# A rare body of the first graph layer written as an engine loop instead of 54 unrolled rounds

## The chip, the cores and the metric

The kernel runs as one program on all 8 cores of a Trainium2 chip. Each core computes one of the 8 batch elements and exchanges nothing with the others. A core has TensorE (matmuls into the accumulation memory `ps`, eight banks), VectorE, ScalarE, GpSimd and SyncE; each engine reads its own list of instructions, and they meet through semaphores. The metric is the device time of one execution, that of the slowest core, in microseconds.

## The reference

Four graph layers follow each other on x (8 x 1024 nodes x 64 features), each applied to the layer norm of x, clipped at zero, and added back to it. Only the first matters here. H is the 1024 x 64 incidence matrix of nodes and hyperedges.

```python
h = x @ W
alpha = softmax(where(H.T > 0, leaky_relu(h @ a_node, 0.2), NEG))
agg = einsum('ben,bnf->bef', alpha, h)                     # one row per hyperedge
beta = sigmoid((h @ a_gn)[:, None, :] + (agg @ a_ge)[:, :, None])
all_he = elu(beta * h + (1.0 - beta) * agg)                # one row per (hyperedge, node)
coefs1 = softmax(where(H > 0, se, NEG))                    # se: a score of each hyperedge
g = einsum('bne,benf->bnf', coefs1, all_he)                # sum over a node's hyperedges
industry = einsum('nm,bmf->bnf', adj / deg, x @ W_ind)
out = softmax-weighted mean of industry and g
```

## The kernel before

The 1024 nodes lie in 8 tiles of 128. In the sum for g only the hyperedges that a node belongs to count, so the kernel numbers them per node (`rank`) and works slot by slot: slot k of a node is its k-th hyperedge. Ten slots (`SLOTS`) are done for every node. For tile t, `gathered(t)` on TensorE (line 589) fetches the ten rows of `agg` by multiplying the selection matrices `sel` with `G`, which holds the rows split into three bf16 parts (30 matmuls, two banks); VectorE forms `dd` (line 911, h minus agg), GpSimd multiplies by `beta` (line 480), VectorE makes `zz` (line 919), ScalarE takes the exponential into `ee` (line 749), VectorE finishes the elu (line 925), GpSimd weighs (line 487), and `summed(tt)` on TensorE adds the ten slots of two tiles, and the tile `extra`, by transposing matmuls (line 648). Between these stand the products with the adjacency matrix (`neighbours`, line 282), whose result VectorE turns into `indT` at line 1013, and the degrees of the nodes: VectorE takes their reciprocal at line 999, TensorE spreads it over the partitions at line 633 (8 matmuls in fp32, two passes each, so 16 in the trace), ScalarE copies it to `rdegT` (line 764).

A node with more than ten hyperedges needs further slots. The largest count of any node is found in the kernel itself and written to `flags`. TensorE, ScalarE and VectorE each load it into a register (`more_flag`, lines 363 to 365) and, further on, run a rare body if it is over 10 (`if_more`, line 359; its `If` at line 360 compiles to a compare and branch). With these inputs no node has more than ten: the flag is not over 10 and all three engines jump over their body. The rare body adds the slots 11 to 64 to `extra`, one after the other, in 54 rounds that Python writes out: `more_tensor` gathers for all eight tiles, `more_scalar` takes two exponentials, `more_vector` does the rest.

Each engine's order is the order of the code. On TensorE the branch stands behind `neighbours(5)` and `unread(3, 6)`, three matmuls whose result nobody reads (line 183, six passes), and ahead of `gathered(5)`, line 633, `neighbours(6)` and `(7)` and `summed(0)`. On VectorE it stands behind the reciprocal (line 999) and ahead of the memset of `more` (line 1005), which tells TensorE that `extra` is final, and of lines 1007, 925, 911 and 919 and then `indT`. On ScalarE it stands behind `slot_exp(2)` and ahead of line 764. At the very end of the program there is another `If` (line 1993) over the body of a fallback, likewise not taken, on these three engines and on SyncE.

Semaphores of a layer are cleared together at its end (`retire_semaphores`), which is why waits in the layer count up (`i + 1`, `2 * i + 2`).

Of the kernel before, what the change touches and what calls it, by code (L numbers as in the profile page):

```python
# [13 lines left out]
E = 64  # L14
P = 128
# [70 lines left out]
def gnn_stack(nc, x, adj_t, adj_n, w0, w1, out):  # L86
# [3 lines left out]
    def sb(name, shape, dt=fp32, scope=life):  # L90
        return scope.enter_context(nc.sbuf_tensor(name, shape, dt))
# [13 lines left out]
    with life:  # L105
# [173 lines left out]
        def adjacency_product(dst, src, q):  # L279

            for par in range(2):
# [24 lines left out]
        mrow = sb("mrow", [1, 2, E], scope=l0)  # L306
        more = sb("more", [1, 1], scope=l0)
        hW, hWi = sb("hW", [P, T, F + 1], scope=l0), sb("hWi", [P, T, F], scope=l0)
        alT = sb("alT", [P, TT, P], scope=l0)
# [27 lines left out]
                        "b2 ind ind_out ind_pre ind_tanh gT pre tanh_g dif dif_tanh mixed back added stats")  # L337
        m_ = sems("more", "own chosen gathered small exp_small z exp_z done")
        ln0 = sems("ln0", LN)
# [23 lines left out]
        def more_flag(eng):  # L363
            eng.wait_ge(k_["flags"], 1)
            return eng.value_load(flags[0:1, 0:1])

        def more_tensor(eng):
            for i in range(E - SLOTS):
                eng.wait_ge(m_["chosen"], i + 1)
                for tt in range(TT):  # L370
                    for par in range(2):
                        for j in range(3):
                            mm = nc.tensor.matmul(got_more(par)[:, tt, :], selx[half(par), columns_of(tt)],
                                                  G[half(par), j, :], start=j == 0, stop=j == 2)
                mm.then_inc(m_["gathered"], 1)

        def more_scalar(eng):
            for i in range(E - SLOTS):
                eng.wait_ge(m_["small"], 2 * i + 2)
                nc.scalar.activation(xs2[:, :, :], xs2[:, :, :], ACT.Exp).then_inc(m_["exp_small"], 1)  # L380
                eng.wait_ge(m_["z"], 2 * i + 2)
                nc.scalar.activation(xe[:, :, :], xz[:, :, :], ACT.Exp, bias=neg_one[:, :]).then_inc(m_["exp_z"], 1)

        def more_vector(eng):
            st = Steps(eng, m_["own"])

            def per_f(col):
                return col[:, :].unsqueeze(2).to_broadcast([P, T, F])
            for i in range(E - SLOTS):
                k = SLOTS + i  # L390
                nc.vector.tensor_scalar(selx[:, :], rank[:, :], float(k + 1), None, ALU.is_equal)\
                    .then_inc(m_["chosen"], 1)
                eng.wait_ge(m_["gathered"], i + 1)
                for par in range(2):
# [8 lines left out]
                                                   got[:, :, 0:F], ALU.subtract))  # L403
                st.did(nc.vector.tensor_scalar(xvalid[:, :], cnt[:, :], float(k + 1), None, ALU.is_ge))
                st.wait()
                eng.wait_ge(m_["exp_small"], i + 1)
                st.did(nc.vector.tensor_scalar(xbeta[:, :], xs2[:, 0, :], 1.0, None, ALU.add))
# [7 lines left out]
                for par in range(2):  # L415
                    nc.vector.scalar_tensor_tensor(of_half(xz[:, :, :], par), of_half(xd[:, :, :], par), 1.0,
                                                   got_more(par)[:, :, 0:F], ALU.add, ALU.add).then_inc(m_["z"], 1)
                eng.wait_ge(m_["z"], 2 * i + 2)
                eng.wait_ge(m_["exp_z"], i + 1)
                st.did(nc.vector.scalar_tensor_tensor(xe[:, :, :], xe[:, :, :], 1.0, xz[:, :, :], ALU.min, ALU.max))  # L420
# [3 lines left out]
                st.did(nc.vector.tensor_tensor(extra[:, :, :], extra[:, :, :], xe[:, :, :], ALU.add))  # L424
                st.wait()

        with nc.Block() as block:
# [1814 lines left out]
```

## Time and profile before

| | us |
|---|---|
| median of 3 runs | 253.29 (253.16 to 253.46) |
| the profiled execution | 253.33 |
| its span on the slowest core (7) | 251.6 |
| spans of the eight cores | 246.9 to 251.6 |
| TensorE busy, core 7 (2469 matmuls, 2469 loads of weights) | 226.8 (90%) |
| VectorE busy | 168.5 (67%) |
| ScalarE busy | 115.3 (46%) |
| GpSimd busy | 33.9 (13%) |

The span runs from the first to the last instruction of a core. "PEclk" is the clock granted to TensorE in tenths of 2.4 GHz. In the waits and the timeline, idle time in front of a group is given with what ended it; "issue" means that the profile shows nothing that the engine waited for. Names such as PEldq or DVEq are the queues (sequencers) of the engines, where branches and semaphore instructions are recorded; they do not count as busy. The blocks of instructions that the engines fetch have queues of their own.

### The profile page before, as it was taken

The page shows a single profiled execution, that of the slowest core. Times are in us where ns is not written, and L with a number is a line of the kernel's source. Part 1 is how long each engine was busy: PE and PEld are TensorE (multiplying, and loading weights), DVE is VectorE, ACT ScalarE, POOL GpSimd, SP SyncE. Part 2 cuts the span into 40 slices and gives each one's busy share as a digit, 9 for nine tenths or more (in the row PEclk, how much of TensorE's full clock was granted, in tenths as well). Part 3 has the DMA queues.
Part 4 walks back from the last instruction along what each step waited for, and adds up shares of the span by engine and source line. Part 5 has one row for each costly group of instructions (what it writes and reads, how often), then busy time and mean ns, then how long its engine had stood idle before and what let it go on. Part 6 is the DMA issues. An engine that isn't in the chain of part 4 may idle for free.

```text
span 251.6 us, 6725 instructions; the slowest of 8 cores (246.9 to 251.6 us)
## 1 busy us (share of the span) xinstructions
PE 226.8 (90%) x2469; PEld 156.6 (62%) x2469; DVE 168.5 (67%) x439; ACT 115.3 (46%) x307; POOL 33.9 (13%) x64
## 2 busy tenths in 40 slices
PE   7959998699987989999999998999899987999981
PEld 7746355486876656667487786777662334678530
DVE  3675858447945799935997367788737768847632
ACT  2521251205341952415433368999737537555100
POOL 5420328428506000000000000000000000000000
PEclk9999599689999999999999999999999999999999
DMA  6999000000000791000000000000029700000001
GB/s 154 302 332 332 29 4 10 5 1 3 4 0 0 122 182 35 0 3 3 0 4 3 3 0 1 3 3 1 4 76 297 297 0 0 5 0 3 0 0 51
DMA packets 2058, 14.28 MB, mean 57 GB/s; under 512 B 224, under 2 KB 224, under 8 KB 736
## 3 DMA queue, kind: packets, MB, share of 16 engines
q1 hardware_dynamic: 1872, 11.64, 14.3%
q0 software_dynamic: 144, 2.10, 4.6%
q8 instruction: 24, 0.39, 0.7%
q14 instruction: 18, 0.15, 0.2%
HBM read 15.57 MB, written 0.26 MB: 63 GB/s over the span
## 4 chain that ended last, share of the span: by engine, by line
PE 48%; DVE 12%; issue 5%; ACT 2%; DVEq 0%; ACTq 0%
PE ps L1318 6%; PE ps L1093 6%; DVE OT L1192 4%; PE ps L1666 3%; PE ps L1718 3%; PE ps L1675 3%; PE ps L282 3%; PE ps L1285 3%; PE ps L1363 3%; PE ps L1346 3%; PE ps L1707 2%; PE ps L183 2%; DVE picks L1868 2%; ACT adjM L1466 2%; PE ps L1698 2%
## 5 line engine op out<-in xcount | busy, mean ns | idle before, releaser
L183 PE MATMUL ps<-ones 128*128 128x128 f32 x176 | 25.4, 290 | 2.3 <-POOL ones L444 1.6
L183 PEld LDWEIGHTS ps<-ones 128*128 128x128 f32 x176 | 22.9, 203 | 4.4 <-issue 4.3
L1466 ACT ACTIVATE adjM<-ps,nmax 128x128 f32<-128x128 f32 x64 | 22.5, 375 | 0.0
L1093 PE MATMUL ps<-adjT,hn 128*64 128x256 f32 x192 | 21.6, 381 | 0.0
L1093 PEld LDWEIGHTS ps<-adjT,hn 128*64 128x64 f32 x192 | 13.4, 137 | 7.2 <-issue 0.7
L1318 PE MATMUL ps<-picks,p 128*64 128x376 bf16 (+1 forms) x192 | 14.8, 312 | 0.0
L480 POOL TENSOR_TENSOR dd<-dd,beta 128x640 f32<-128x640 f32 x8 | 10.9, 1370 | 21.9 <-DVE beta L931 12.4
L1466 ACT ACTIVATION_READ_ACCUMULATOR adjM<-ps,nmax 128x1 f32 x64 | 13.9, 217 | 0.0
L1854 DVE SCALAR_TENSOR_TENSOR picks<-picks 128x512 f32<-128x512 f32 x16 | 10.0, 686 | 5.0 <-ACT picks L1796 5.0
L1318 PEld LDWEIGHTS ps<-picks,p 128*64 128x64 bf16 x192 | 10.9, 110 | 3.5 <-issue 0.3
L1363 PE MATMUL ps<-ident,adjM 128*128 128x128 f32 x64 | 10.0, 279 | 3.2 <-DVE adjM L1549 3.2
L1796 ACT ACTIVATE picks<-ps,w_s 128x512 f32<-128x512 f32 x16 | 9.9, 692 | 6.3 <-PE ps L1675 4.0
L1541 DVE TENSOR_REDUCE nmax<-ps 128x4 f32<-128x512 f32 x16 | 10.9, 686 | 2.3 <-PE ps L1352 2.3
L487 POOL TENSOR_TENSOR ee<-ee,wgt 128x640 f32<-128x640 f32 x8 | 11.1, 1396 | 9.4 <-DVE ee L925 8.8
L1549 DVE TENSOR_TENSOR adjM<-adjM,rz 128x512 f32<-128x512 f32 x16 | 11.1, 692 | 1.7
L282 PE MATMUL ps<-adjT,hWi 128*64 128x512 f32 x32 | 11.9, 835 | 0.0
L1475 ACT ACTIVATE adjM<-ps 128x512 f32<-128x512 f32 x16 | 9.6, 599 | 3.4 <-PE ps L1363 3.3
L1807 ACT ACTIVATE picks<-picks,ntop 128x1024 f32<-128x1024 f32 x8 | 9.2, 1146 | 4.2 <-DVE ntop L1872 4.0
L589 PEld LDWEIGHTS ps<-G,sel 64*128 64x128 bf16 x240 | 7.6, 95 | 5.0 <-issue 4.9
L1868 DVE CUSTOM_DVE_ANT_0 picks<-ps,adj 128x1024 f32<-128x1024 f32 x8 | 9.8, 1224 | 1.2 <-DVE tick L1866 0.5
L648 PEld LDWEIGHTS ps<-ident,ee 128*64 128x64 f32 x160 | 9.8, 143 | 0.9 <-issue 0.6
L1707 PE MATMUL ps<-ident,picks 128*128 128x128 f32 x64 | 8.6, 278 | 1.8 <-DVE picks L1877 1.3
(330 smaller groups left out, 478.3 us busy)
## 6 DMA issues: line engine op xcount, KB each, us to landing
adjT<-adj_t SPq DMA_DIRECT2D x8, 1024.0 KB, 13.5
adj<-adj_n POOLq DMA_DIRECT2D x1, 2048.0 KB, 15.4
w_s<-w SPq DMA_DIRECT2D x1, 1701.0 KB, 22.9
w_s<-w SPq DMA_DIRECT2D x1, 704.5 KB, 7.7
w_s<-w SPq DMA_DIRECT2D x1, 257.0 KB, 2.9
xs<-x SPq DMA_DIRECT2D x1, 256.0 KB, 2.6
out<-adj SPq DMA_DIRECT2D x1, 256.0 KB, 2.9
```

What stands on the lines that cost most here:

```text
L183: nc.tensor.matmul(bank[b][:, 0:P], ones[:, :], ones[:, :], start=True, stop=True)
L282: mm = nc.tensor.matmul(dst[half(par), :], src[:, q, :], adjT[:, q, par * HALF:(par + 1) * HALF], start=q == 0, stop=q == T - 1)
L480: nc.gpsimd.tensor_tensor(dd[:, t % RING, :, :], dd[:, t % RING, :, :], beta[:, t, :].unsqueeze(2).to_broadcast([P, SLOTS, F]), ALU.mult)\
L487: nc.gpsimd.tensor_tensor(ee[:, t, :, :], ee[:, t, :, :], wgt[:, t, :].unsqueeze(2).to_broadcast([P, SLOTS, F]), ALU.mult)\
L1093: mm = nc.tensor.matmul(hid_in[a][half(par), :], hn[:, q, :], adjT[:, q, at:at + HALF // 2], start=False, stop=q == T - 1, skip_group_chec ...
L1318: mm = nc.tensor.matmul(bank[u % 6][half(par), 0:8 * cap], part[:, q, :], Sel[:, g0, 0:cap, :], start=q == q0 and j == 0, stop=q == q1 - 1 ...
L1363: mm = nc.tensor.transpose(bank[4 + par][:, i * P:(i + 1) * P], Pb[:, s % 2, par, i, :], ident[:, :])
L1466: nc.scalar.activation(Pb[:, s % 2, par, i, :], bank[2 * (s % 2) + par][:, i * COLS:(i + 1) * COLS], ACT.Exp, bias=top_g[:, s, par, i:i + ...
L1541: nc.vector.tensor_reduce(top_g[:, s, par, :], bank[2 * (s % 2) + par].rearrange("p (b c) -> p b c", b=WIDE), X, ALU.max, negate=True).the ...
L1549: nc.vector.tensor_tensor(Pb[:, s % 2, par, :, :], Pb[:, s % 2, par, :, :], rz[:, s, par, :].unsqueeze(2).to_broadcast([P, WIDE, COLS]), A ...
L1707: mm = nc.tensor.transpose(bank[4 + j // 4][:, j % 4 * P:(j % 4 + 1) * P], Po[:, t % 2, j * P:(j + 1) * P], ident[:, :])
L1868: nc.vector.tensor_tensor_reduce(U[:, t % 2, :], ps[:, b:b + 2, :].rearrange("p a n -> p (a n)"), adj16[:, t, :], 1.0, -3.0e38, ALU.mult, ...
```

## The change

The 54 rounds become one round inside a loop that the engines run themselves (`Fori`). Since the code of each round is now the same, nothing in it may depend on the round's number. So each wait goes to a fixed value and the waiting engine clears the semaphore behind it (`passed`); VectorE's own semaphore is cleared at the end of a round; and the number of the slot is held in a new tile `slot` ([P, 1], fp32), set to 11 ahead of the loop and raised by one in each round, with a semaphore of its own. The comparison for `xvalid` moves to the front of the round. Nothing outside the rare bodies is edited, apart from the tile and the semaphore.

```diff
+        slot = sb("slot", [P, 1], scope=l0)
...
-        m_ = sems("more", "own chosen gathered small exp_small z exp_z done")
+        m_ = sems("more", "own slot chosen gathered small exp_small z exp_z done")
...
+        def passed(eng, sem, value):
+
+            eng.wait_ge(sem, value)
+            eng.sem_clear(sem)
+
         def more_tensor(eng):
-            for i in range(E - SLOTS):
-                eng.wait_ge(m_["chosen"], i + 1)
+            with eng.Fori(0, E - SLOTS):
+                passed(eng, m_["chosen"], 1)
...
         def more_scalar(eng):
-            for i in range(E - SLOTS):
-                eng.wait_ge(m_["small"], 2 * i + 2)
+            with eng.Fori(0, E - SLOTS):
+                passed(eng, m_["small"], 2)
...
-                eng.wait_ge(m_["z"], 2 * i + 2)
+                passed(eng, m_["z"], 2)
...
         def more_vector(eng):
-            st = Steps(eng, m_["own"])
...
-            for i in range(E - SLOTS):
-                k = SLOTS + i
-                nc.vector.tensor_scalar(selx[:, :], rank[:, :], float(k + 1), None, ALU.is_equal)\
+            nc.vector.memset(slot[:, :], float(SLOTS + 1)).then_inc(m_["slot"], 1)
+            with eng.Fori(0, E - SLOTS):
+                st = Steps(eng, m_["own"])
+                passed(eng, m_["slot"], 1)
+                nc.vector.tensor_scalar(selx[:, :], rank[:, :], slot[:, :], None, ALU.is_equal)\
                     .then_inc(m_["chosen"], 1)
-                eng.wait_ge(m_["gathered"], i + 1)
+                st.did(nc.vector.tensor_scalar(xvalid[:, :], cnt[:, :], slot[:, :], None, ALU.is_ge))
+                passed(eng, m_["gathered"], 1)
...
+                eng.sem_clear(m_["own"])
+                nc.vector.tensor_scalar(slot[:, :], slot[:, :], 1.0, None, ALU.add).then_inc(m_["slot"], 1)
+            passed(eng, m_["slot"], 1)
```

On TensorE, at the branch, the list of instructions before (matmuls into `ps` from the moving and the stationary tile; `selx` is read in the rare body alone):

```order
L282 MATMUL ps<-adjT,hWi 64x512 x4
L183 MATMUL ps<-ones 128x128 x3
L360 COMPARE_AND_BRANCH
L373 MATMUL ps<-G,selx 128x66 x1296
L360 UNCONDITIONAL_BRANCH
L585 UNCONDITIONAL_BRANCH
L589 MATMUL ps<-G,sel 128x64 x30
L633 MATMUL ps<-ident,rdeg 64x128 x8
```

and after, where line numbers behind the edit are 9 higher (589 is 598, 633 is 642):

```order
L183 MATMUL ps<-ones 128x128 x3
L361 COMPARE_AND_BRANCH
L374 UNCONDITIONAL_BRANCH
L371 ISA
L379 MATMUL ps<-G,selx 128x66 x24
L374 REGISTER_ALU
L374 COMPARE_AND_BRANCH
L361 UNCONDITIONAL_BRANCH
L594 UNCONDITIONAL_BRANCH
L598 MATMUL ps<-G,sel 128x64 x30
L642 MATMUL ps<-ident,rdeg 64x128 x8
```

What stands ahead of the branch and behind the body is the same; between them 1296 matmuls have become 24, with a semaphore clear (ISA) and the loop's counter and branch. On VectorE 54 rounds of 19 operations stood between the branch and the memset of `more`; here is the end of the last round and what follows it, before:

```order
L420 SCALAR_TENSOR_TENSOR xe<-xe,xz 128x512
L422 TENSOR_TENSOR xe<-xe,xwgt 128x512
L424 TENSOR_TENSOR extra<-extra,xe 128x512
L360 UNCONDITIONAL_BRANCH
L1005 UNCONDITIONAL_BRANCH
L1005 MEMSET more 1x1
L1007 TENSOR_SCALAR b_rep<-ones,w_s 128x128
L925 SCALAR_TENSOR_TENSOR ee<-ee,zz 128x640
```

and the end of the loop's only round after:

```order
L430 TENSOR_TENSOR extra<-extra,xe 128x512
L432 ISA
L433 TENSOR_SCALAR slot<-slot 128x1
L395 REGISTER_ALU
L395 COMPARE_AND_BRANCH
L371 ISA
L361 UNCONDITIONAL_BRANCH
L1014 UNCONDITIONAL_BRANCH
L1014 MEMSET more 1x1
L1016 TENSOR_SCALAR b_rep<-ones,w_s 128x128
L934 SCALAR_TENSOR_TENSOR ee<-ee,zz 128x640
```

What follows the body is again the same and in the same order; one round of operations stands ahead of it now.

## Rows read from the trace of the kernel before

**Rows 1.** The cores: span and mean granted clock.

```profile
core 0: 249.7 us, clock 0.974
...
core 4: 249.3 us, clock 0.981
...
core 6: 248.5 us, clock 0.981
core 7: 251.6 us, clock 0.970
```

**Rows 2.** Part 2 of the page, core 7: TensorE's granted clock in 40 slices.

```profile
PEclk9999599689999999999999999999999999999999
```

**Rows 3.** The waits of 40 to 54 us, core 7: engine, line, releaser, us, times, longest.

```profile
ACT rdegT L764 <- PE ps L633: 9.7, 1, 9.7
...
DVE more L1005 <- issue: 2.7, 1, 2.7
```

**Rows 4.** The source view of line 360, core 7: op, count, ns min/median/max, start.

```profile
L360 ACTq COMPARE_BRANCH  x1: 45/45/45, 37.5 to 37.5; - x1
L360 PEldq COMPARE_BRANCH  x1: 3848/3848/3848, 39.1 to 39.1; - x1
L360 DVEq COMPARE_BRANCH  x1: 72/72/72, 43.2 to 43.2; - x1
```

**Rows 5.** Timeline of TensorE, core 7: start, us, line, tiles, shape, count [idle before].

```profile
41.55 0.94 PE L183 MATMUL ps<-ones 128*128 128x128 f32 x6
43.14 1.05 PE L589 MATMUL ps<-G,sel 64*128 64x64 bf16 x30 [0.66 <-issue]
44.12 0.32 PE L633 MATMUL ps<-ident,rdeg 128*64 128x128 f32 x1
46.41 1.75 PE L633 MATMUL ps<-ident,rdeg 128*64 128x128 f32 x14 [1.97 <-issue]
...
51.26 2.94 PE L648 MATMUL ps<-ident,ee 128*64 128x128 f32 x39
```

**Rows 6.** Timeline of VectorE, core 7.

```profile
43.15 0.20 DVE L999 RECIPROCAL rdeg<-rdeg 128x8 f32<-128x8 f32 x1
46.00 0.06 DVE L1005 MEMSET more<- 1x1 f32 x1 [2.65 <-issue]
...
51.96 0.69 DVE L1013 TENSOR_TENSOR indT<-ps,rdegT 128x512 f32<-128x512 f32 x1 [3.39 <-PE ps L282]
```

**Rows 7.** Part 3 of the page, the queues of instructions: packets, MB, share.

```profile
q8 instruction: 24, 0.39, 0.7%
q14 instruction: 18, 0.15, 0.2%
```

**Rows 8.** The source view of line 1993, core 7: the last branch.

```profile
L1993 SPq COMPARE_BRANCH  x1: 45/45/45, 250.6 to 250.6; - x1
```

**Rows 9.** The source view of line 2147, core 7: what stands behind the last branch.

```profile
L2147 SPq DRAIN  x1: 7/7/7, 250.8 to 250.8; - x1
L2147 DVEq DRAIN  x1: 23/23/23, 251.3 to 251.3; - x1
```

**Rows 10.** Timeline of core 3, the same stretch.

```profile
40.30 0.94 PE L183 MATMUL ps<-ones 128*128 128x128 f32 x6
...
44.76 0.98 PE L633 MATMUL ps<-ident,rdeg 128*64 128x128 f32 x14 [1.76 <-issue]
...
47.74 0.69 DVE L1013 TENSOR_TENSOR indT<-ps,rdegT 128x512 f32<-128x512 f32 x1 [0.42 <-PE ps L282]
```

**Rows 11.** Timeline of core 4, then of core 0, the same stretch.

```profile
42.19 0.94 PE L183 MATMUL ps<-ones 128*128 128x128 f32 x6
...
49.93 0.69 DVE L1013 TENSOR_TENSOR indT<-ps,rdegT 128x512 f32<-128x512 f32 x1 [0.51 <-PE ps L282]
...
41.66 0.94 PE L183 MATMUL ps<-ones 128*128 128x128 f32 x6
...
50.41 0.69 DVE L1013 TENSOR_TENSOR indT<-ps,rdegT 128x512 f32<-128x512 f32 x1 [1.50 <-PE ps L282]
```

More of the change, by code:

```diff
@@ L403, in more_vector @@
                                                    got[:, :, 0:F], ALU.subtract))
-                st.did(nc.vector.tensor_scalar(xvalid[:, :], cnt[:, :], float(k + 1), None, ALU.is_ge))
                 st.wait()
-                eng.wait_ge(m_["exp_small"], i + 1)
+                passed(eng, m_["exp_small"], 1)
                 st.did(nc.vector.tensor_scalar(xbeta[:, :], xs2[:, 0, :], 1.0, None, ALU.add))
@@ L417, in more_vector @@
                                                    got_more(par)[:, :, 0:F], ALU.add, ALU.add).then_inc(m_["z"], 1)
-                eng.wait_ge(m_["z"], 2 * i + 2)
-                eng.wait_ge(m_["exp_z"], i + 1)
+                passed(eng, m_["exp_z"], 1)
                 st.did(nc.vector.scalar_tensor_tensor(xe[:, :, :], xe[:, :, :], 1.0, xz[:, :, :], ALU.min, ALU.max))
```

## The prediction

> **What bounds the kernel now.** I began with the spans of the cores: the eight do not wait for each other, so the time is that of the slowest, core 7 at 251.6 us; cores 0 and 4 come next, and no other takes over 248.5 [rows 1]. The profiled execution took 253.33 us, so 1.73 us lie outside the span; it stands 0.04 us above the median of the three runs, 253.29. TensorE is busy in 90% of core 7's span, so I looked for the places where it is not. The slices show its clock at half in the fifth, and partly at half in the eighth and ninth [rows 2]. The later place is where the rare body is skipped. In the table of waits for 40 to 54 us the largest entry without any releaser, "issue", stands there: 2.7 us of VectorE before `more` [rows 3], and TensorE stands for 1.97 us inside line 633 in the same way [rows 5]. The two have one thing in common there, the branch of line 360. The source view of that line shows three branches, and TensorE's own lasts 3848 ns, from 39.1 us, where the others last 45 and 72 ns [rows 4].
>
> Read the two engines' rows on core 7 in order of time. TensorE ends its filler matmuls (line 183) at 41.55 + 0.94 = 42.49, starts the 30 gathers (line 589) only at 43.14, starts line 633 at 44.12, does two of its passes and then stands for 1.97 us until 46.41, though nothing it waits for is late: the reciprocal that line 633 needs ended at 43.15 + 0.20 = 43.35 [rows 5, 6]. The branch record ends at 39.1 + 3.85 = 42.97, 0.17 us before the gathers. VectorE ends that reciprocal at 43.35 and starts the memset, its first instruction behind the branch, at 46.00 [rows 6]. So each engine stands idle at its jump, TensorE in two pieces, and both ask for nothing. What comes from outside is instructions: the queues carry blocks of 0.39 MB / 24 = 16 KB for TensorE and 0.15 MB / 18 = 8 KB for the others [rows 7].
>
> My reading: the taken branch lands in a block of code that is not on the chip. For TensorE the first fetch hides in part behind work that it had queued (the branch was taken at 39.1, work lasted to 42.49, 0.65 us of idleness remain). The landing lies close before the end of its block; 30 gathers are 60 instructions, and with the wait and the first loads of line 633 about 64 are executed before the second standstill. That is the next block being fetched. VectorE pays one fetch in full, 2.65 us. ScalarE branches at 37.5 and has nothing to do until 48.4 (it waits for line 633), so its fetch costs nothing [rows 3, 4].
>
> A page of the Trainium skill, "Runtime: NRT & Kernel Launch", section on instruction fetch mechanics, says that fetching ahead is sequential and that a taken branch outside the two blocks at hand must fetch its target first. The trace agrees, with 2.65 us for VectorE's.
>
> **The change part by part.** *The jump.* Before, the branch of TensorE steps over 1296 matmuls, each with its load of weights, and 54 waits: about 2650 instructions. In its span TensorE executes 2469 matmuls, as many loads and some 300 waits, about 5240 instructions, from 24 blocks of which a few are fetched in vain [rows 7]: at least 218 in a block, at most 75 bytes each. I take 64, so 256 in a block of 16 KB and 128 in one of 8 KB, and ten blocks stepped over. VectorE steps over 54 x 19 = 1026 operations and their waits, ScalarE over 108 activations. After, the body is one round: 24 matmuls with 24 loads, one wait, a clear, a counter and a branch (some 56 instructions), 24 operations and some 18 waits on VectorE (some 48), and some 12 on ScalarE. Where TensorE lands then follows from the standstill: the edge of a block lies 64 instructions behind the old landing, so it lies 64 + 2650 behind the branch. Edges repeat every 256, thus the branch itself stands 256 x 11 - 2714 = 102 instructions behind an edge, and the new landing some 158 behind it: the same block, with a hundred to spare. TensorE's fetch goes, and the second one too, because its next block was asked for when it entered this one, over 100 instructions earlier. VectorE's jump is under half of one of its 128-instruction blocks, so it ends in the same block or the next, which sequential fetching has brought; I take 0.1 us for it. The nearest row for a short jump is SyncE's last one: branch at 250.6, next instruction at 250.8, where VectorE's long jump at the end has its next at 251.3 [rows 8, 9].
>
> *What that is worth on TensorE.* Core 3 shows the same stretch without the half clock. From the first gather to line 633 it is 44.12 - 43.14 = 0.98 us; from the second pass of line 633 to `indT` it is 47.74 - 44.76 = 2.98 us at full clock; one pass lies before (0.06). So from the end of the filler to `indT` 0.98 + 0.06 + 2.98 = 4.02 us are needed [rows 5, 10]. Taken:
> core 7: 51.96 - 42.49 = 9.47, surplus 5.45;
> core 4: 49.93 - 43.13 = 6.80, surplus 2.78;
> core 0: 50.41 - 42.60 = 7.81, surplus 3.79;
> core 3: 47.74 - 41.24 = 6.50, surplus 2.48 [rows 5, 6, 10, 11].
> Of core 7's 5.45 about 2.9 is standing (0.65 + 1.97, and the pipeline's refill) and the rest is half clock: its 14 passes of line 633 take 1.75 us where core 3's take 0.98, with nothing between them but the clock. It fell after the standstill began. The ninth slice (50.3 to 56.6 us) shows 0.8 [rows 2], so some 2 us of it ran at half clock, to about 52.5, past `indT` at 51.96; I add 0.3 us for the transposes of line 648 in that rest. The half clock leaves with the standstill that comes before it: I take all of it, and keep 0 as the other end.
>
> *What is late next.* Line 633 needs the reciprocal, which ends at 43.35 on core 7, while the gathers would end at 42.49 + 0.98 = 43.47: hidden by 0.12 us. `indT` needs VectorE's operations behind the branch, memset to `zz`, which take 2.57 us on every core (core 7: 46.00 to 48.57) and would end at 43.45 + 2.57 = 46.0, while line 282 ends at 42.49 + 4.02 - 0.17 = 46.3. So TensorE still ends last there, by 0.3 us. GpSimd and ScalarE are fed by these and shift with them. Behind `indT` every core's schedule is the same as before.
>
> *The rest of the edit* is at nothing: `slot` moves the tiles behind it by a few bytes, and the operation that reads `hW` from such an odd place (line 911) already takes as long as its neighbour without it (0.82 and 0.81 us on every core); one more semaphore is cleared in the same sweep, hidden behind the barrier or at most 0.05 us; the clears, the memset of `slot` and the loop counter all stand inside the skipped body.
>
> *The sum.* Core 7: 251.6 - 5.45 - 0.3 = 245.8. Core 4: 249.3 - 2.8 = 246.5. Core 0: 249.7 - 3.8 = 245.9. The others: at most 248.5 - 2.5 = 246.0. The slowest core changes: core 4 now, whose early part was slowest and whose middle had no half clock. 246.5 + 1.73 = **248.2 us**. Of the 5.8 us taken from core 7, 0.7 are not seen, since core 4 ends later.
>
> **The rivals.** *A part stays.* If only VectorE's fetch remains (its landing just over an edge whose block isn't there), its `zz` ends 2.7 us later; line 657 has up to 2.4 us of room there, so the price is 0 to 2.3 us. If a half clock stays on core 4 or 7, the price is 0.8 for line 633 and up to 1.7 for line 282 (5.45 - 2.9 - 0.8). Either gives 249 to 250.5; take 249.9. For it: I know VectorE's edges less well than TensorE's. Against it: the order of cause in the rows.
>
> *Any taken jump costs a fetch, however short.* Then the same blocks are missed and the time stays at 253.3. Against it stands SyncE's 0.2 us [rows 8, 9].
>
> *Slower.* As in the last case the middle keeps its price, and moving all later code by a number of instructions that is no whole block puts an edge just behind the landing of the last jump on VectorE, which ends the kernel at 251.3. Then two fetches follow each other there, as on TensorE now: +1.97 to +2.3 us [rows 3, 9], 255.4 us. It decides only if both hold; a single edge there, with the middle repaired, would give 248.2 + 2.0 = 250.2 and belongs to the first rival in its size.
>
> A page of the Trainium skill speaks against this kind of edit: the same section of "Runtime: NRT & Kernel Launch" counts runtime control flow as expensive and says that kernels prefer to be unrolled. By that a round of the loop costs more than an unrolled one; here no round is run, as no row of `selx` is in the trace, and the sum does not change. Were the body taken, it would be otherwise.
>
> **How the numbers follow.** Forecast, all of it goes: 0.78, from 247.2 (no core with core 4's slow early part: 245.9 + 1.73 = 247.6, less 0.4 for what else differs between executions, twice the 0.15 to 0.2 us between the runs) to 249.0. A part stays: 0.13, 249.0 to 250.5. No change: 0.05, 253.3. Slower: 0.04, 255.4. What can be told from no change is 0.2%, 0.5 us. Faster thus has 0.78 + 0.13 = 0.91, same 0.05, slower 0.04. The range takes in the forecast and most of the first rival: 247.2 to 250.3.
>
> **What would show it.** Right: TensorE's branch record short (well under 1 us) and no "issue" entry of line 633's successor (642) or of the gathers behind the branch; `more` within 0.3 us of the reciprocal; the passes of 642 at 0.98 us for 14; `indT` 4.0 us behind the filler on every core; no half clock from the eighth slice on; one or two instruction blocks fewer on TensorE's queue. The end of the span, from the last branch on, unchanged at about 3.2 us on VectorE. Wrong: 2 us or more still before `more` or in 642; a half clock without a standstill before it, which would take the size of the gain away but not its sign; a last landing over 3.5 us behind its branch; or a core whose early part, untouched by this edit, came out slower than 43.2 us at the end of its filler.

## The result and the profile after

The changed kernel takes **249.18 us** (median of four runs, 248.51 to 249.52), the kernel before 253.22 in the same minutes: the ratio is 0.985, with an interval of 0.981 to 0.989. The forecast was 248.2 with a range of 247.2 to 250.3. The profiled execution took 249.2 us; its slowest core is core 4, with a span of 247.7. In a later job one execution of it took 266.0 us, with the clock of cores 0 to 3 at 0.86 to 0.94; it is left out of the row "after, again" below.

The slowest core of the kernel after, span and clock (the others take 245.1 to 247.2 us):

```profile
core 4: 247.7 us, clock 0.980
```

From the page of the kernel after (core 4), the granted clock in 40 slices and TensorE's queue of instructions:

```profile
PEclk9999689999999999999999999999999999999997
q8 instruction: 22, 0.36, 0.6%
```

The dip that begins in the fifth slice is the one that [rows 2] show too; that of the eighth and ninth is gone. TensorE's queue carries 22 blocks where [rows 7] has 24 (a second profile of the kernel after shows 21, so one block more or less is within the scatter).

The source view of the branch, line 361 now (core 4):

```profile
L361 PEldq COMPARE_BRANCH  x1: 245/245/245, 40.2 to 40.2; - x1
```

TensorE's record has shrunk from 3848 ns [rows 4] to 245. The timeline of core 4, TensorE first, then VectorE (start, us, line, tiles, shape, count, idle time before):

```profile
42.67 0.94 PE L183 MATMUL ps<-ones 128*128 128x128 f32 x6
43.54 1.06 PE L598 MATMUL ps<-G,sel 64*128 64x64 bf16 x30
44.62 1.09 PE L642 MATMUL ps<-ident,rdeg 128*64 128x128 f32 x16
...
47.23 2.38 PE L657 MATMUL ps<-ident,ee 128*64 128x128 f32 x40
...
50.76 1.55 PE L666 MATMUL ps<-indT,w_s 128*128 128x512 f32 x3
...
44.27 0.20 DVE L1008 RECIPROCAL rdeg<-rdeg 128x8 f32<-128x8 f32 x1
44.91 0.06 DVE L1014 MEMSET more<- 1x1 f32 x1 [0.43 <-issue]
...
47.61 0.69 DVE L1022 TENSOR_TENSOR indT<-ps,rdegT 128x512 f32<-128x512 f32 x1
...
58.40 0.82 DVE L934 SCALAR_TENSOR_TENSOR ee<-ee,zz 128x640 f32<-128x640 f32 x1
...
242.68 0.69 DVE L1981 TENSOR_TENSOR adj<-adj,ps 128x512 f32<-128x512 f32 x1 [0.33 <-PE ps L199]
```

TensorE runs through: the filler ends at 42.67 + 0.94 = 43.61, the gathers (598) follow at once, the 16 passes of line 642 are one unbroken group at full clock, and `indT` starts 47.61 - 43.61 = 4.00 us behind the filler, where core 4 needed 6.80 before [rows 11]. VectorE's idle time in front of `more` is 0.43 us where it was 2.65 [rows 6].

The end, from the source views of lines 2002 (last branch) and 2156 (what stands behind it), core 4:

```profile
L2002 PEldq COMPARE_BRANCH  x1: 3341/3341/3341, 242.9 to 242.9; - x1
L2002 DVEq COMPARE_BRANCH  x1: 72/72/72, 243.9 to 243.9; - x1
...
L2156 DVEq DRAIN  x1: 42/42/42, 247.4 to 247.4; - x1
```

The last branch, untouched by the edit, still costs about what the middle one used to: 3.3 us in TensorE's record and 3.5 us from branch to drain on VectorE.

### The profile page after: what moved, and what is told of

The parts are those of the page before. It is cut to its first block, busy times and chain, and to the rows that moved or that the text cites. A ratio compares the mean times of both kernels' runs of the same rounds, so it can differ in the third digit from the quotient of the medians.

```text
span 247.7 us, 6725 instructions; the slowest of 8 cores (245.1 to 247.7 us)
## 1 busy us (share of the span) xinstructions
PE 223.8 (90%) x2469; PEld 154.6 (62%) x2469; DVE 169.1 (68%) x439; ACT 115.8 (47%) x307; POOL 33.4 (13%) x64
## 4 chain that ended last, share of the span: by engine, by line
PE 42%; DVE 12%; ACT 7%; issue 7%; DVEq 0%; ACTq 0%
ACT adjM L1475 7%; PE ps L1327 6%; PE ps L1102 6%; DVE OT L1201 4%; PE ps L1675 3%; PE ps L1727 3%; PE ps L1684 3%; PE ps L1294 3%; PE ps L1716 2%; DVE picks L1877 2%; PE ps L282 2%; PE ps L183 2%; PE ps L1707 2%; PE ps L1339 1%; PE ps L1372 1%
## 5 line engine op out<-in xcount | busy, mean ns | idle before, releaser
L183 PE MATMUL ps<-ones 128*128 128x128 f32 x176 | 25.9, 295 | 2.3 <-POOL ones L453 1.6
L183 PEld LDWEIGHTS ps<-ones 128*128 128x128 f32 x176 | 23.5, 207 | 4.4 <-issue 4.3
L1372 PEld LDWEIGHTS ps<-ident,adjM 128*128 128x128 f32 x64 | 6.7, 141 | 5.8 <-issue 5.8
L1168 ACT ACTIVATE adjM<-adjT,far_col 128x512 bf16<-128x512 f32 x16 | 10.1, 710 | 0.0
```

The costliest lines, as they stand in the source:

```text
L183: nc.tensor.matmul(bank[b][:, 0:P], ones[:, :], ones[:, :], start=True, stop=True)
L1168: nc.scalar.activation(adjM[:, q, par * HALF:(par + 1) * HALF] .rearrange("p (b t r) -> p b t r", t=TT, b=BLOCKS), rows.rearrange("p (t b ...
L1372: mm = nc.tensor.transpose(bank[4 + par][:, i * P:(i + 1) * P], Pb[:, s % 2, par, i, :], ident[:, :])
```

## The experiments

My theory was that of the prediction: each engine's taken jump waits for the block of instructions in which it lands, and TensorE's also for the block behind it; TensorE's two standstills and the half clock that they bring are the whole gain. The runs were made in three jobs, on three chips, each with its own runs of the kernel before. Times are best compared within a job:

| kernel | us (median, lowest to highest) | before in that job | ratio, interval |
|---|---|---|---|
| VectorE written out | 249.17 (248.70 to 249.55) | 254.14 | 0.982, 0.977 to 0.987 |
| TensorE written out | 256.68 (256.11 to 257.10) | 254.14 | 1.012, 1.006 to 1.017 |
| before, 52 rounds | 250.15 (249.93 to 250.49) | 254.14 | 0.986, 0.981 to 0.991 |
| no branch | 248.34 (247.95 to 248.52) | 254.14 | 0.978, 0.973 to 0.983 |
| 80 never-run operations | 248.53 (248.21 to 248.97) | 252.98 | 0.982, 0.977 to 0.986 |
| 90 never-run operations | 249.82 (249.68 to 249.94) | 252.98 | 0.987, 0.983 to 0.991 |
| 59 never-run operations | 248.68 (248.16 to 249.04) | 252.98 | 0.983, 0.979 to 0.987 |
| a wait on TensorE | 255.27 (254.88 to 255.48) | 252.98 | 1.008, 1.005 to 1.012 |
| 80 and early flag | 248.40 (247.83 to 248.84) | 252.81 | 0.982, 0.979 to 0.985 |
| after, again | 248.75 (247.99 to 249.08) | 252.81 | 0.983, 0.980 to 0.986 |
| early flag | 249.05 (248.09 to 249.45) | 252.81 | 0.984, 0.981 to 0.988 |
| 80 again | 248.41 (247.75 to 248.62) | 252.81 | 0.982, 0.979 to 0.985 |

### TensorE's jump alone, and VectorE's alone

VectorE's body written out again, TensorE's and ScalarE's left as loops:

```diff
         def more_vector(eng):
...
-            with eng.Fori(0, E - SLOTS):
+            for _ in range(E - SLOTS):
```

> The loop stays on TensorE and ScalarE; VectorE's rare body is written out in 54 rounds again, with the new waits and clears, so only VectorE's jump is long. Theory (a jump costs the fetch of the block it lands in, each engine for itself): TensorE's branch record stays short (about 245 ns) and nothing stands in the gathers or in line 642's passes; VectorE pays 2.65 to 2.85 us before `more`, so `zz` ends about 2.2 us later and `indT` starts some 6.1 us behind the end of the filler on cores with a fast early part, or less where line 282 has the room (up to 2.1 us lost, since TensorE would have needed `zz` only about 0.3 us later than it came). From after's 249.2 that gives 249.5 to 251.2, most likely 250.8. Rival (TensorE's jump alone counts, VectorE's fetch hides in line 657's room): 249.2. Rival (the gain came from VectorE's jump): 253.2.

Timeline of its core 7, TensorE, then VectorE:

```profile
42.35 0.94 PE L183 MATMUL ps<-ones 128*128 128x128 f32 x6
...
47.12 2.40 PE L657 MATMUL ps<-ident,ee 128*64 128x128 f32 x40
...
50.67 1.98 PE L666 MATMUL ps<-indT,w_s 128*128 128x512 f32 x4
...
46.81 0.06 DVE L1014 MEMSET more<- 1x1 f32 x1 [2.65 <-issue]
...
49.30 0.68 DVE L1022 TENSOR_TENSOR indT<-ps,rdegT 128x512 f32<-128x512 f32 x1
...
57.72 0.82 DVE L928 SCALAR_TENSOR_TENSOR zz<-dd,ps 128x640 f32<-128x640 f32 x1 [1.29 <-POOL dd L489]
...
58.84 0.81 DVE L934 SCALAR_TENSOR_TENSOR ee<-ee,zz 128x640 f32<-128x640 f32 x1
```

The rows are as expected, `indT` 49.30 - 43.29 = 6.01 us behind the filler's end (42.35 + 0.94), but the time is the first rival's: 249.17, not the 250.8 that I held likeliest. Most of VectorE's fetch is hidden. Line 657 starts 47.12 - 43.29 = 3.83 us behind the filler, 0.21 later than in after (47.23 - 43.61 = 3.62), and `indT` ends at 49.98, 0.69 us before its first reader on TensorE, line 666, starts. In after it ended at 48.30, almost 2.5 us before that reader (50.76). So `indT` was never what comes late next. VectorE's other product is `more`, which line 657 needs (it is ready here at 46.87, and the line starts at 47.12).

The fetch is not free, though. GpSimd, which works on what VectorE hands it, falls behind as well (line 928 needs its product `dd`), and VectorE waits 1.29 us for it. Line 934 behind it starts 58.84 - 47.12 = 11.72 us after line 657, where after needs 58.40 - 47.23 = 11.17. All eight cores of this kernel show 11.72 to 11.73, all eight of after 11.16 to 11.17. So by the rows the standstill costs 0.21 + 0.55 = 0.76 us. The time does not show it: from line 657 to VectorE's last operation core 7 needs only 0.20 us more than after's core 4, since 0.35 comes back at line 1921 (see the section on the ends of blocks), and its early part and its last landing came out shorter (filler to 43.29 instead of 43.61, last operation to end 4.40 us instead of 4.98).

The counterpart, TensorE's body written out, the others loops:

```diff
         def more_tensor(eng):
-            with eng.Fori(0, E - SLOTS):
+            for _ in range(E - SLOTS):
```

> The counterpart: TensorE's rare body is written out in 54 rounds again, VectorE and ScalarE keep the loop. Theory: TensorE's branch record is long again (about 3.8 us), it stands twice behind it (0.65 and about 2 us), and VectorE's gap before `more` stays at 0.6 us. The time goes back to 252.0 to 253.3, most likely 252.8, since VectorE's 2.65 us lay beside TensorE's standstills. The edge of the next block should lie only some 11 instructions behind the landing here, so the second standstill should come within the gathers. Rival (each engine's jump carries half of the gain): about 251.2.

The source view of its branch on core 2, the slowest, and TensorE's timeline there:

```profile
L361 PEldq COMPARE_BRANCH  x1: 3617/3617/3617, 40.3 to 40.3; - x1
...
44.06 0.30 PE L598 MATMUL ps<-G,sel 64*128 64x64 bf16 x5 [0.43 <-issue]
47.10 1.51 PE L598 MATMUL ps<-G,sel 64*128 64x64 bf16 x25 [2.73 <-issue]
48.54 1.97 PE L642 MATMUL ps<-ident,rdeg 128*64 128x128 f32 x16
50.30 3.63 PE L282 MATMUL ps<-adjT,hWi 128*64 128x512 f32 x8
```

All of the gain is gone again, and more: 256.68, outside my range (252.0 to 253.3) and slower than the kernel before. The place of the second standstill was right, five gathers or ten instructions behind the landing. What I had not drawn from it is its price. Before, 64 instructions were executed while the next block came and 1.97 us remained; here ten are, and 2.73 remain. Half clock follows on all eight cores: line 282 takes 2.13 to 3.63 us where after has 1.92, while in the kernel before cores 3 and 4 kept the full clock. The second standstill is 2.70 to 3.01 us on the eight cores. VectorE waits 0.43 before `more`, as in after.

### Where a landing lies in its block

The kernel before with 52 rounds instead of 54:

```diff
-            for i in range(E - SLOTS):
+            for i in range(E - SLOTS - 2):
```

> The kernel before with 52 written-out rounds instead of 54 on all three engines (the last two rounds of the rare body, which never runs, are left out). All jumps stay long, but TensorE lands 98 instructions further from the end of its block. Theory (the second standstill is the next block, asked for only when TensorE has landed, and the landing lies close before its edge): the first standstill (0.65 us at the gathers, branch record about 3.8 us) and VectorE's 2.65 us stay, the second, inside the passes of line 633, vanishes or moves behind them and is short. The time falls from 253.2 to 249.9 to 251.5. Rival (two standstills belong to every long jump, wherever it lands): 253.2, with 1.97 us inside line 633 as before.

Its core 6 (the slowest), TensorE and VectorE:

```profile
43.58 1.05 PE L589 MATMUL ps<-G,sel 64*128 64x64 bf16 x30 [0.57 <-issue]
44.56 1.09 PE L633 MATMUL ps<-ident,rdeg 128*64 128x128 f32 x16
...
46.78 0.06 DVE L1005 MEMSET more<- 1x1 f32 x1 [2.90 <-issue]
```

and from its core 2, the line for which `more` came late:

```profile
45.12 2.40 PE L648 MATMUL ps<-ident,ee 128*64 128x128 f32 x40 [0.19 <-DVE more L1005]
```

The jump is as long as ever, yet 4.0 us of the kernel before are gone, by a landing that lies 98 instructions further from the end of its block. The second standstill is away, the first (0.57) stays, the clock does not fall. The time lies in the theory's range, and it shows that the second standstill hangs on where TensorE lands and is not a part of every long jump. Together with its place in the run with TensorE written out, this fits the next block.

The same on VectorE, with operations that are never run at the head of its body, 80 in one kernel and 90 in the other:

```diff
         def more_vector(eng):
+            for _ in range(80):
+                nc.vector.memset(slot[:, :], float(SLOTS + 1))
```

> The kernel after with 80 more operations (memsets of `slot`) at the head of VectorE's rare body, which is never run: VectorE jumps over some 130 instructions instead of 50. Counting blocks of 128 instructions, the landing should be among the last instructions of the block behind the one that holds the branch. Theory (a jump into the block at hand or the next costs no fetch): the gap between VectorE's branch and `more` stays at 0.61 us, `more` idle 0.43. The blocks behind it begin elsewhere, so the time may move by up to 0.6 us either way: 248.6 to 249.8. Rival (the length of the jump decides, and 130 instructions are long): 2.8 us in front of `more`.

> As the one before with 90 operations instead of 80: ten never-run instructions more. Theory: the landing is now in the second block behind the branch's, which nobody has fetched, so the gap jumps from 0.61 to 2.8 us though the jump is only 7% longer; TensorE keeps its short branch record and its unbroken passes. The time hardly follows, since the run with VectorE's 54 rounds had the same gap and took 249.2: 248.6 to 249.8. Rival (cost grows smoothly with the length of the jump): a gap within 0.1 us of the one before.

VectorE with 80 (core 6):

```profile
44.56 0.20 DVE L1010 RECIPROCAL rdeg<-rdeg 128x8 f32<-128x8 f32 x1
45.19 0.06 DVE L1016 MEMSET more<- 1x1 f32 x1 [0.43 <-issue]
...
47.55 0.82 DVE L922 TENSOR_TENSOR dd<-hW,ps 128x640 f32<-128x640 f32 x1 [1.09 <-issue]
```

and with 90 (core 7):

```profile
47.29 0.06 DVE L1016 MEMSET more<- 1x1 f32 x1 [2.65 <-issue]
```

Ten instructions more in a jump of 130 turn 0.43 us into 2.65: a threshold, not a slope. By the count, with 80 the landing is in the block behind the branch's and so near its end that the following block is not there a few operations later; VectorE stands for 1.09 us in front of line 922, a smaller copy of TensorE's second standstill (from the reciprocal's end at 44.76 to 47.55 it is 2.79 us, as long as a fetch in full, with some work in between). The Trainium skill, "Runtime: NRT & Kernel Launch", section on instruction fetch mechanics, says that a taken branch out of the two pages at hand forces a fetch of the target's page; the trace agrees, with 0.43 and 2.65 us on the two sides of that boundary. The place of the standstills came out as expected. The times, 248.53 and 249.82, lie just outside what I expected on either side, and the 1.3 us between them are more than "the time hardly follows". By the traces 0.2 to 0.4 of it lies between the filler and line 657, and 0.7 to 0.9 in the stretch from there to VectorE's last operation. Of this 0.55 is GpSimd's delay: with 90, as in the run with VectorE written out, all eight cores wait 1.29 us for `dd` at line 930, and with 80 none does. Where the remaining 0.2 to 0.3 arises is open.

### Is it the fetch or the standstill that brings the half clock?

```diff
                 eng.wait_ge(k_["deg_n"], 1)
+                eng.wait_ge(k_["z"], 5)
```

> The kernel after with one wait more on TensorE, ahead of line 642: it waits for the fifth `zz` of VectorE, which comes some 3 us later, so TensorE stands idle at the place of the old standstill, but no block of instructions is fetched. It tells the standstill from the fetch as the cause of the half clock. Theory (the clock falls because TensorE stands, whatever it stands for): some 2 to 3 us of idleness in front of 642, and on some cores passes of 642 and of line 282 at twice their time; the slowest core loses 3 us and up to 2 us more of clock: 251.5 to 254.5, most likely 252.8. Rival (the half clock belongs to the fetch): the passes take 0.98 us for 14 on every core and the time is 249.2 plus the idleness alone, 251.7 to 252.3.

Its core 4 on TensorE, the slowest:

```profile
42.97 0.94 PE L183 MATMUL ps<-ones 128*128 128x128 f32 x6
...
48.09 1.97 PE L643 MATMUL ps<-ident,rdeg 128*64 128x128 f32 x16 [3.19 <-DVE zz L929]
49.82 3.66 PE L282 MATMUL ps<-adjT,hWi 128*64 128x512 f32 x8
53.24 2.80 PE L658 MATMUL ps<-ident,ee 128*64 128x128 f32 x40
```

A standstill alone can do it. No block is fetched there (the branch record is 245 ns), and still the 16 passes take 1.97 us instead of 1.09 and line 282 takes 3.66 instead of 1.92: half clock. It is so on seven of the eight cores; on core 0 the passes stay at 1.09 and only line 282 is slow (3.47). Of the 53.24 - 43.91 = 9.33 us from the filler's end to line 658, 3.6 are work and 3.2 the wait; the other 2.5 are clock. I had that loss at up to 2 and the time at 252.8 (at most 254.5); it is 255.27, 6.1 us over after's 249.18. A wait of 3.2 us on TensorE costs nearly twice its length here.

### What the short jump costs

The kernel after without the three rare bodies and their branches:

```diff
-                if_more(eng, need, more_tensor)
...
-                if_more(eng, need, more_scalar)
...
-                if_more(eng, need, more_vector)
```

> The kernel after with the three rare bodies and their branches left out altogether (no node of these inputs needs them). Theory: a short taken jump costs 0.5 to 0.6 us on VectorE, hidden, and 0.2 us on TensorE, beside work; so without the branch the gap before `more` falls from 0.61 to 0.1 us and the time is that of after within 0.3 us: 248.9 to 249.4. Rival (the short jumps still cost on the path, as `more` waits for nothing else and `indT` started 0.35 us late in after): 248.6 or less, with `indT` 3.6 to 3.7 us behind the filler instead of 4.0.

Its slowest core, 6:

```profile
42.63 0.94 PE L183 MATMUL ps<-ones 128*128 128x128 f32 x6
...
47.20 2.38 PE L656 MATMUL ps<-ident,ee 128*64 128x128 f32 x40
...
44.24 0.20 DVE L1006 RECIPROCAL rdeg<-rdeg 128x8 f32<-128x8 f32 x1
...
44.38 0.06 DVE L1011 MEMSET more<- 1x1 f32 x1
...
47.57 0.69 DVE L1019 TENSOR_TENSOR indT<-ps,rdegT 128x512 f32<-128x512 f32 x1
```

`more` follows the reciprocal at once, so VectorE's short jump did cost half a microsecond, but line 656 starts 47.20 - 43.57 = 3.63 us behind the filler, as in after (3.62): it costs nothing on the path. Yet the kernel takes 248.34, 0.6 below my theory's lower figure, and in the range of the rival; the rival's reason is not there, as `indT` still starts 47.57 - 43.57 = 4.00 us behind the filler. The gain comes from later, where the two kernels' code is the same: from line 656 to VectorE's last operation its core 6 needs 194.8 us, where after's core 4 needs 195.4 from line 657.

### Where the later instructions meet the ends of blocks

59 never-run operations at the head of VectorE's body move those ends to places where VectorE has room:

```diff
         def more_vector(eng):
+            for _ in range(59):
+                nc.vector.memset(slot[:, :], float(SLOTS + 1))
```

> The kernel after with 59 never-run operations at the head of VectorE's rare body. Only the places at which VectorE's later instructions cross from one block of 128 to the next move: away from line 1921 (0.46 us at 233 us in after), line 1550 (0.60 at 155 us), 996 and 252, to places where VectorE has room or does not lead. Theory (each such crossing costs about 0.35 us at the instruction behind it, and after has them in worse places than before): the stretch from `indT` to the last operation of VectorE gets 0.2 to 0.5 us shorter on a core of undisturbed clock, and the time falls from 249.2 to 248.7 to 249.0. Rival (the crossings cost nothing and the differences are scatter): 249.2, within 0.1.

It gave 248.68, at the lower edge of what was expected, with 194.7 to 194.9 us from `indT` to VectorE's last operation on five of its cores, where after's core 4 has 195.1. As that was set beside after's time on another chip, after and the kernel with 80 operations were run once more side by side:

> The kernel after, unchanged, on the same chip and in the same minutes as the three others. Every theory: 249.2, between 248.5 and 249.6, with the stretch from line 657 to VectorE's last operation at 195.4 us and `indT` 4.0 to 4.25 us behind the filler on every core.

> The run with 80 never-run operations once more, beside after on one chip. Theory (places of the block boundaries are worth 0.5 to 0.6 us here): 248.4 to 248.8, with 194.8 to 195.0 us from line 657 to VectorE's last operation on undisturbed cores. Rival (scatter): within 0.2 us of after.

After, core 3, TensorE, then VectorE:

```profile
47.23 1.04 PE L657 MATMUL ps<-ident,ee 128*64 128x128 f32 x15
...
155.08 0.69 DVE L1550 TENSOR_REDUCE nmax<-ps 128x4 f32<-128x512 f32 x1 [0.60 <-PE ps L1361]
...
232.41 0.38 DVE L1916 BATCH_NORM_AGGREGATE ln_two<-ln_six 128x2 f32<-128x6 f32 x4
233.24 0.43 DVE L1921 TENSOR_TENSOR adj<-adj,ln_two 128x256 f32<-128x256 f32 x1 [0.46 <-DVE ln_two L1916]
...
242.64 0.69 DVE L1981 TENSOR_TENSOR adj<-adj,ps 128x512 f32<-128x512 f32 x1 [0.33 <-PE ps L199]
```

The kernel with 80 operations, core 3 as well (its line numbers are 2 higher):

```profile
47.28 1.95 PE L659 MATMUL ps<-ident,ee 128*64 128x128 f32 x32
...
154.77 0.69 DVE L1552 TENSOR_REDUCE nmax<-ps 128x4 f32<-128x512 f32 x1 [0.25 <-PE ps L1363]
...
232.17 0.38 DVE L1918 BATCH_NORM_AGGREGATE ln_two<-ln_six 128x2 f32<-128x6 f32 x4
232.65 0.42 DVE L1923 TENSOR_TENSOR adj<-adj,ln_two 128x256 f32<-128x256 f32 x1
...
242.10 0.69 DVE L1983 TENSOR_TENSOR adj<-adj,ps 128x512 f32<-128x512 f32 x1 [0.33 <-PE ps L199]
```

Both cores enter at the same point (47.23 and 47.28) and do the same work, but VectorE's last operation starts at 242.64 in the one and 242.10 in the other: 195.41 against 194.82 us. One step of 0.35 is at line 1921, which starts 233.24 - 232.41 = 0.83 us behind line 1916 where the other kernel needs 0.48, on every core in both profiles of after, and on no core of the kernels with 59 or 80 or of the kernel before. The same line does the same work in the same kernel at 227.12 us, 0.48 behind its line 1916, so it belongs to the place and not to the operation. Line 1550 at 155 us shows the same 0.35 (0.60 against 0.25), of which a part is taken back behind it: by line 1916 the gap between the two kernels is (232.41 - 47.23) - (232.17 - 47.28) = 0.29, at the end 0.59. My reading, that these are the ends of blocks of 128 instructions, is supported by the fact that never-run instructions alone move them; which instruction stands at an end is worked out by counting, not read from a row.

The Trainium skill, "Runtime: NRT & Kernel Launch", section on instruction fetch mechanics, says that crossing from one page to the next is mostly hidden. On VectorE, where it leads, the rows show 0.35 us at each of these two lines, and the measurement decides.

In time the difference is 248.75 against 248.41, at the edge of what these runs separate. Taken with the earlier runs (ten of each) the medians are 248.87 and 248.43.

### Two more kernels for the end

VectorE's load of the last flag ahead of its last addition, alone and with the 80 operations:

```diff
+                need["vector"] = flag(eng)
                 eng.wait_ge(c_["base"], 1)
                 eng.wait_ge(c_["back"], 1)
                 nc.vector.tensor_tensor(late[4], late[3], bank[4], ALU.add).then_inc(c_["sum"], 1)
                 eng.wait_ge(c_["sum"], 1)
-                need["vector"] = flag(eng)
```

> The kernel after with only VectorE's load of the last flag moved ahead of its last addition. Theory: the last branch of VectorE comes 0.3 us earlier; the end of the span follows by 0.1 to 0.2 us, then TensorE's landing (up to 4 us, from an earlier branch) and SyncE's branch behind it are last: 248.9 to 249.2. Rival (the whole 0.3 is seen): 248.9 or less.

> The kernel after with both changes that the runs so far speak for: 80 never-run operations at the head of VectorE's rare body (blocks of VectorE begin elsewhere), and VectorE's load of the last flag moved ahead of its last addition, so that its last branch starts about 0.3 us earlier. Theory: 0.5 to 0.65 us from the blocks, and of the 0.3 us only 0.1 to 0.2, since SyncE and TensorE are done with their own landings only 0.1 to 0.3 us earlier than VectorE: 248.2 to 248.7 beside 249.2 of after, most likely 248.4. Rival (the 248.5 of the run with 80 operations was scatter of the early part): 249.1 or more.

The last addition of the first (core 1):

```profile
243.39 0.69 DVE L1982 TENSOR_TENSOR adj<-adj,ps 128x512 f32<-128x512 f32 x1 [0.60 <-PE ps L199]
```

It waits 0.60 us where after's waits 0.33, because the load now stands in front of it; the branch does not come earlier. Its core 1 ends the filler at 43.90 and branches at 244.2, core 1 of after at 44.00 and also at 244.2. Alone it gives 249.05, no gain beside after's 248.75, and with the 80 operations 248.40, which is what they give without it. My theory for it is wrong, the figures of 0.1 to 0.2 us too. The best of these kernels that still hold the rare body are those with the 80 operations, 248.40 and 248.41: ratio 0.982 to the kernel before.

## Why the prediction was right, and where it was not

**The cause: right.** Both standstills of TensorE and VectorE's one are instruction fetches at a taken jump. Taking TensorE's jump back alone loses everything (256.68). Taking VectorE's back alone loses nothing that the time shows (249.17), and 0.76 us by the rows. The count of instructions by which the new landing was placed in the branch's own block, a hundred from its end, held: a record of 245 ns, no second standstill, two blocks fewer (three in the second profile).

**The half clock: right that it comes with the standstill, but not each standstill brings it.** That the fetch is not needed for it is shown: a wait on VectorE brought it as well, and in the same stretch of both profiles of after, without a standstill, all 16 cores run line 282 in 1.92 us. Its length does not decide. In the kernel before, core 4 stood for 1.97 us and kept the full clock, core 0 stood for 1.50 and lost it (core 4, then core 0):

```profile
46.95 0.98 PE L633 MATMUL ps<-ident,rdeg 128*64 128x128 f32 x14 [1.97 <-issue]
...
45.84 1.76 PE L633 MATMUL ps<-ident,rdeg 128*64 128x128 f32 x14 [1.50 <-issue]
```

From 44 to 50 us the granted clock there is 1.00 on cores 3 and 4 and 0.63 to 0.78 on the six others, after standstills of 1.48 to 1.99 us. Those of 2.70 and more brought it on every core, and those of 0.34 to 0.73 in the kernel with 52 rounds on none. What decides in between is open. On cores 3 and 6 of after the clock falls once more, to a mean of 0.72 between 70 and 76 us, behind this stretch, which contradicts "no half clock from the eighth slice on"; those cores are not the slowest.

**`indT` 4.0 us behind the filler on every core: right on five.** It is 4.00 on cores 0, 1, 2, 4 and 5 and 4.24 to 4.25 on 3, 6 and 7, where line 642 now waits for the reciprocal, as on core 6 of after:

```profile
42.01 1.09 PE L642 MATMUL ps<-ident,rdeg 128*64 128x128 f32 x16 [0.16 <-DVE rdeg L1008]
```

The 0.12 us by which I called it hidden was core 7's, and the margin differs from core to core.

**"What is late next": wrong.** I held `indT` for the next thing on the path, 0.3 us away, and priced VectorE's fetch at 0 to 2.3 us. The first reader of `indT` on TensorE is line 657 of the kernel before, which is line 666 of after, and in after it starts 2.5 us after `indT` has ended. The prediction names this room ("up to 2.4 us") and should have taken it off: of 2.7 us some 0.3 are left, not 2.3. What VectorE's jump does delay are two other things. One is line 657 of after, by way of `more`, where the room is about as long as the fetch: core 2 of the kernel with 52 rounds waits 0.19 us. The other is GpSimd, which I had only shifting along with the others: it comes late with `dd`, and 0.55 us of that stay. So the first part of the rival "a part stays" was worth some 0.8 us. The forecast did not suffer, since it had the fetch going; my expectation for the first experiment did, by 1.6 us.

**VectorE's short jump at 0.1 us: wrong in size.** It takes 0.43 us of idleness, on every core of after and with 59 and 80 operations alike, so `more` starts 0.44 us behind the reciprocal and not within 0.3. It is hidden.

**The missing microsecond.** The forecast put core 4 at 246.5 and got 247.7. By its own terms:

| term | forecast | measured | difference |
|---|---|---|---|
| core 4's filler ends | 43.13 | 43.61 | +0.48 |
| filler to `indT` | 4.02 | 4.00 | -0.02 |
| `indT` to VectorE's last operation | 194.70 | 195.07 | +0.37 |
| from there to the end | 4.65 | 4.98 | +0.33 |
| outside the span | 1.73 | 1.5 | -0.2 |

The first is mostly a draw, as far as the runs show. Before the branch both kernels run the same code, but the half clock of the fifth slice falls differently on each core and in each execution: between 28 and 32 us the granted clock is 0.50 to 0.83 on four cores of the kernel before and 1.00 on the other four. In the 14 profiled executions of this study the latest filler of any core ends between 43.01 and 44.00, with a median of 43.65. Before's 43.13 was among the lowest, and I took it for the rule. The one lower is the kernel before with 52 rounds, so a small part that belongs to the edit is not excluded. The step that failed is that core 4's early part (filler to 43.13) was kept as it was; the prediction had named a later end, over 43.2 us, as one of the things that would make it wrong. That the slowest core was again core 4, as forecast, is luck too: in the other three executions of the result it is core 3 twice and core 0.

The second is the step "**Behind `indT` every core's schedule is the same as before**". The order is the same; where the list is cut into blocks is not. The 0.35 us of line 1921, which no core of the kernel before has, is this.

The third is the last landing, 3.5 us from branch to drain, which is the limit that I had set. On the other seven cores of the same execution it is 3.0 to 3.2, as before. So it is a scatter of one fetch, and it hit the slowest core.

## What to carry to other kernels

Code that is never run has a price if a jump over it lands in a block of instructions that isn't there: look in the waits for idle time that asks for nothing, on several engines, with a branch in front of it. What such an engine's standstill costs is asked of everything that it feeds, TensorE's next reader and GpSimd too, and not of its own length. What TensorE's own costs is its length and, on most cores here, the half clock after it. And before a body is rewritten, it is worth seeing where its landing lies: two rounds fewer gave 4.0 us where the loop on TensorE gave 5.0 in the same job, and an unlucky landing made a kernel slower than the one it came from. What a round of the loop costs when it is run stays open, as no input here has a node with more than ten hyperedges.

## What the runs showed of the hardware that I had not expected

- VectorE's standstill of 2.65 us costs 0.21 us at TensorE and 0.55 us by way of GpSimd, 11 us behind the place where it happened.
- A landing's place in its block matters as much as the jump. On the cores shown TensorE's next block costs 0, 1.97 or 2.73 us for landings 162, 64 and some 11 instructions before the end of theirs. The instruction counts are my estimate, from the 24 blocks and about 5240 instructions of the kernel before; the places of the standstills bear them out.
- A taken jump into the block behind still stops VectorE for 0.43 us, and TensorE's record is 245 ns.
- VectorE is delayed by 0.35 us at places that never-run instructions move, with no jump at all; by my count these are the steps from one block into the next. Kernels with the same work, alike up to line 657, differ by 0.6 us behind it.
- A wait of 3.2 us on TensorE gave 2.5 us of half clock on top. Standstills of 1.5 to 2.0 us gave it on six cores of the kernel before and not on two.
